# DLRM tower on one core: index spreads copied to SBUF, one interleaved TensorE order, three vector banks

**Profile.** The page is one execution under the profiler, slowest core; times in us unless marked ns, Lnnn a source line. Parts: engine busy times, 40 slices in busy tenths (PEclk is TensorE's granted clock), DMA queues, the critical chain, the costliest instruction groups (busy, mean ns, idle before and its releaser), DMA issues.

```text
span 470.9 us, 14003 instructions
## 1 busy us (share of the span) xinstructions
PE 373.0 (79%) x6304; PEld 328.3 (70%) x6304; DVE 290.1 (62%) x457; ACT 115.0 (24%) x214; POOL 252.1 (54%) x260
## 2 busy tenths in 40 slices
PE   0685761598889986998889888998899788997827
PEld 0674650586879775896779777986788677976726
DVE  3795712896729844396739854894469562973312
ACT  4223111112421142112421133114211331113403
POOL 5777777400777347760777357754776277710000
PEclk9987995699989989799999999999999998999959
DMA  6644325300225111330225112511243022400030
GB/s 215 216 147 134 91 61 149 112 0 1 59 55 165 29 37 52 123 96 0 60 53 162 33 44 59 161 46 34 53 139 81 17 57 62 154 17 4 3 109 1
DMA packets 19599, 36.42 MB, mean 77 GB/s; under 512 B 7036, under 2 KB 12884, under 8 KB 19540
## 3 DMA queue, kind: packets, MB, share of 16 engines
q0 software_dynamic: 8192, 16.79, 13.6%
q1 hardware_dynamic: 9428, 18.21, 11.7%
q10 hardware_dynamic: 1920, 0.52, 0.5%
HBM read 28.42 MB, written 7.09 MB: 75 GB/s over the span
## 4 chain that ended last, share of the span: by engine, by line
DVE 45%; PE 37%; issue 7%; ACT 5%; DMA 4%; SPq 1%; ACTq 1%; DVEq 0%
DVE onehot L629 39%; PE ps_g L387 11%; PE ps_h L397 6%; PE ps_v L367 5%; PE ps_h L398 5%; DVE vectors L639 3%; PE ps_v L351 2%; ACT vectors L512 2%; PE ps_h L415 2%; PE ps_h L429 2%; DMA staging<-in_small_tables 2%; DVE table_lo L685 1%; PE ps_v L353 1%; PE ps_i L335 1%; DMA staging<-in_w_pairs 1%
## 5 line engine op out<-in xcount | busy, mean ns | idle before, releaser
L312 POOL DMA_INDIRECT rows<-in_tbl,idx x256 | 251.9, 984 | 161.7 <-PE ps_v L367 84.2
L629 DVE TENSOR_SCALAR onehot<-ps_i,rown_sb 128x512 fp32r<-128x512 f32 x320 | 213.9, 743 | 11.7 <-PE ps_v L353 6.5
L351 PE MATMUL ps_v<-onehot,table_hi 128*128 128x256 f32 x640 | 172.1, 304 | 25.4 <-DVE onehot L629 21.5
L353 PE MATMUL ps_v<-onehot,table_lo 128*128 128x256 f32 x640 | 161.7, 287 | 0.0
L351 PEld LDWEIGHTS ps_v<-onehot,table_hi 128*128 128x128 f32 x640 | 124.7, 195 | 41.8 <-issue 23.8
L353 PEld LDWEIGHTS ps_v<-onehot,table_lo 128*128 128x128 f32 x640 | 125.0, 195 | 0.0
L512 ACT COPY vectors<-ps_v 128x512 f32<-128x512 f32 x72 | 44.9, 625 | 201.5 <-PE ps_v L353 177.3
L387 PE MATMUL ps_g<-vectors 128*32 128x27 f32 x4096 | 54.2, 197 | 24.5 <-DVE vectors L639 12.5
L387 PEld LDWEIGHTS ps_g<-vectors 128*32 128x32 f32 x4096 | 46.4, 114 | 34.6 <-issue 31.0
L639 DVE COPY vectors<-ps_v 128x512 f32<-128x512 f32 x32 | 22.1, 690 | 44.2 <-PE ps_v L367 44.2
L367 PE MATMUL ps_v<-eye_sb,rows 128*128 128x128 f32 x256 | 38.6, 290 | 12.0 <-ACT vectors L512 10.8
(11 more groups left out here) (46 smaller groups left out, 267.9 us busy)
## 6 DMA issues: line engine op xcount, KB each, us to landing
grams_out<-work SPq DMA_DIRECT2D x8, 864.0 KB, 3.8
rows<-in_tbl,idx POOLq DMA_INDIRECT x256, 2.5
staging<-in_small_tables SPq DMA_DIRECT2D x7, 512.0 KB, 3.9
work<-in_small_tables SPq DMA_DIRECT2D x3, 512.0 KB, 5.4
x<-in_dense SPq DMA_DIRECT2D x6, 128.0 KB, 2.8
work<-grams_out SPq DMA_DIRECT2D x8, 78.0 KB
work<-grams_out SPq DMA_DIRECT2D x8, 72.0 KB
staging<-in_w_dense SPq DMA_DIRECT2D x1, 512.0 KB, 5.1
```

What stands on the lines that cost most here:

```text
L312: nc.gpsimd.indirect_dma_start(rows[u][:, v, :], None, tables[f], bass.IndirectOffsetOnAxis(ap=idx[:, t, u, f:f + 1], axis=0),).then_inc(r ...
L351: nc.tensor.matmul(to, table_hi[:, l, chunk, :], a, start=chunk == 0 and h == 0, stop=False, skip_group_check=True)
L353: last = nc.tensor.matmul(to, table_lo[:, l, chunk, :], a, start=False, stop=chunk == CHUNKS - 1, skip_group_check=True)
L629: last = nc.vector.tensor_scalar(onehot[:, unit % RING, c, :, :], ps_i[pair % 2][:], rown_sb[:, chunk:chunk + 1], None, ALU.is_equal)
```

**Timings so far.**

| | before |
|---|---|
| time, median of 3 (us) | 475.15 (471.78 to 475.7) |
| the profiled execution: time, span (us) | 472.69, 470.9 |
| TensorE matmuls, busy (us) | 373.0 (79%) |
| VectorE busy | 290.1 (62%) |
| of it the 320 compares (L629) | 213.9 |
| ScalarE busy | 115.0 (24%) |
| GpSimd busy (gathers) | 252.1 (54%) |
| chain that ended last: VectorE, TensorE | 45%, 37% |
| mean granted TensorE clock | 0.937 |

**Reference program.**

```python
# B = 2048 rows, 26 embedding features, D = 128
e = jnp.stack([tbl_f[ids[:, f]] for f in range(26)], axis=1)     # tables of 1000, 1250, 12500 or 125000 rows
sd = jnp.einsum('bfd,bd->bf', e, dense)
ss = jnp.einsum('bfd,bgd->bfg', e, e)
z = jnp.concatenate([dense, sd, ss[:, iu, ju]], axis=1)          # iu, ju: pairs i < j
h = jnp.concatenate([z, dense], axis=1)                          # 607 values
h = jnp.maximum(h @ W_top1 + b_top1, 0.0)                        # 512
h = jnp.maximum(h @ W_top2 + b_top2, 0.0)                        # 256
y = h @ W_top3
```

**Change tried.** The ids that TensorE spreads into PSUM (one bank in place of two) are copied by ScalarE to an SBUF tile, `spread`, and the compares read that. The bank set free becomes a third vector bank. TensorE's order in a tile puts the transposes of half 0 and layer 1 between the five pairs, and layer 3 runs two tiles behind. The ids of the next tile's first pair are spread as soon as the last pair's lookups are issued. `W_top1` is rounded and split within the second tile, after its first compares, and the copies of products wait for the outgoing DMA alone. In the last tile two queues share the regrouping DMAs. The diff, cut to its core:

```diff
--- before.py
+++ after.py
+IN_LATER_TILES = ([0, turned_block(0, 0), 1, turned_block(0, 1), 2, turned_block(0, 2), turned_block(0, 3), 3, 4]
+                  + [turned_block(1, g) for g in range(GB)])
+V_BANKS = 3
...
-        ids_row = sb("ids_row", [NL, 2, TILE], F32R)
+        ids_row = sb("ids_row", [NL, TILE], F32R)
         pick = sb("pick", [NL, NL], F32R)
+        spread = sb("spread", [P, 2, TILE], F32)
...
-        ps_v = [psum(f"ps_v{b}", [P, 512]) for b in range(2)]
+        ps_v = [psum(f"ps_v{b}", [P, 512]) for b in range(V_BANKS)]
         ps_g = [psum(f"ps_g{b}", [P, BQ, COLUMNS]) for b in range(GRAM_BANKS)]
-        ps_i = [psum(f"ps_i{b}", [P, 2, TILE]) for b in range(2)]
+        ps_i = psum("ps_i", [P, 2, TILE])
...
+        W2, WD, W1 = NL, NL + 1, NL + 2
+
+        def regroup_out(queue, t):
+            queue.wait_ge(act_grams, 2 * t + 2)
+            queue.wait_ge(dve_grams, 2 * t + 2)
             queue.dma_start(grams_out[t], grams.rearrange("p j q -> p (j q)")).then_inc(sent, 16)
+
+        def regroup_back(queue, t, some):
+
             queue.wait_ge(sent, (t + 1) * 16)
+            if t == 0:
+                queue.wait_ge(lo_made, WD + 1)
+            else:
+                queue.wait_ge(pairs_hi_out, t)
+                queue.wait_ge(pairs_split, t)
...
+            place_free(W2)
+            sp.dma_start(staged[W2 % STAGES].rearrange("p (k n) -> p k n", k=M1), w2.rearrange("(k p) n -> p k n", p=P)
+                         ).then_inc(staged_in[W2 % STAGES], 16)
+            place_free(WD)
+            sp.dma_start(staged[WD % STAGES].rearrange("p (h n) -> p h n", h=2), w1_dense
+                         ).then_inc(staged_in[WD % STAGES], 16)
+
+            sp.wait_ge(lo_made, W2 + 1)
             for n, r in enumerate(ROWS):
                 sp.dma_start(w1_raw[FIRST[n]:FIRST[n] + r], w1_pairs[0:r, KC * n:KC * n + KC, :]).then_inc(w1_in, 16)
-
-            sp.wait_ge(lo_made, item_w2() + 1)
-            for t in range(tiles):
-                if t > 0:
-                    if t + 1 < tiles:
-                        load_looked(t + 1)
-                    grams_ready(sp, t - 1)
-                    regroup(sp, t - 1)
-                    if t + 1 < tiles:
-                        load_x(t + 1)
-                    store(t - 1)
-            grams_ready(sp, tiles - 1)
-            regroup(sp, tiles - 1)
-            store(tiles - 1)
+            for t in range(1, tiles):
+                if t + 1 < tiles:
+                    load_looked(t + 1)
+                regroup_out(sp, t - 1)
+                regroup_back(sp, t - 1, range(len(ROWS)))
+                if t >= 2:
+                    store(t - 2)
+                if t + 1 < tiles:
+                    load_x(t + 1)
+            t = tiles - 1
+            regroup_out(sp, t)
+            regroup_back(sp, t, range(0, len(ROWS), 2))
+            store(t - 1)
+            store(t)
...
+            def spread_ids(t, pair):
+
+                before = unit_number(t, pair)
                 if pair == 0:
+                    pe.wait_ge(looked_rounded, t + 1)
+                if before > 0:
+                    pe.wait_ge(spread_out, before)
                 for h in range(2):
                     l = 2 * pair + h
+                    last = nc.tensor.matmul(ps_i[:, h, :], pick[:, l:l + 1].to_broadcast([NL, P]), ids_row[:],
+                                            start=True, stop=True)
                 last.then_inc(ids_spread, 1)
 
...
+                if pair == LB - 1 and t + 1 < tiles:
+                    spread_ids(t + 1, 0)
...
+            spread_ids(0, 0)
+            for pair in range(3):
+                look_up(0, pair)
             pe.wait_ge(eye_in, 16)
-            turn(FIRST_TILE, 0)
-            lookups(FIRST_TILE, range(3, LB))
-            spread((0, 1), 0)
+            turn(0, 0, range(GB))
+            look_up(0, 3)
+            look_up(0, 4)
             pe.wait_ge(spare_zeroed, 1)
-            multiply(FIRST_TILE, 0)
-            multiply(FIRST_TILE, 1)
-            turn(FIRST_TILE, 1)
-            multiply(FIRST_TILE, 2)
-            multiply(FIRST_TILE, 3)
+            multiply(0, 0)
+            multiply(0, 1)
+            turn(0, 1, range(GB))
+            multiply(0, 2)
+            multiply(0, 3)
             for t in range(1, tiles):
-                tile, before = (0, t), (0, t - 1)
-                lookups(tile, range(LB))
-                if t + 1 < tiles:
-                    spread((0, t + 1), 0)
-                turn(tile, 0)
-                multiply(tile, 0)
+                look_up(t, 0)
+                if t >= 2:
+                    layer3(t - 2)
+                turn(t, 0, [0])
+                look_up(t, 1)
+                turn(t, 0, [1])
+                look_up(t, 2)
+                turn(t, 0, [2])
                 if t == 1:
-                    pe.wait_ge(lo_made, ITEMS)
-                layer1(before, range(0, 2))
-                multiply(tile, 1)
-                layer1(before, range(2, M1))
-                turn(tile, 1)
-                multiply(tile, 2)
-                layer2(before, range(M2))
-                multiply(tile, 3)
-                layer3(before)
-            layer1((0, tiles - 1), range(M1))
-            layer2((0, tiles - 1), range(M2))
-            layer3((0, tiles - 1))
+                    pe.wait_ge(lo_made, W1 + 1)
+                layer1(t - 1, 0)
+                turn(t, 0, [3])
+                look_up(t, 3)
+                layer1(t - 1, 1)
+                layer1(t - 1, 2)
+                look_up(t, 4)
+                layer1(t - 1, 3)
+                multiply(t, 0)
+                layer2(t - 1, 0)
+                multiply(t, 1)
+                turn(t, 1, range(GB))
+                layer2(t - 1, 1)
+                multiply(t, 2)
+                multiply(t, 3)
+            layer3(tiles - 2)
+            for m in range(M1):
+                layer1(tiles - 1, m)
+            for m in range(M2):
+                layer2(tiles - 1, m)
+            layer3(tiles - 1)
...
                 act.wait_ge(products, t * BATCHES + k + 1)
                 if t > 0:
-                    act.wait_ge(regrouped, t * MOVES * 16)
+                    act.wait_ge(sent, t * 16)
...
+            def take_spread(t, pair):
+                before = unit_number(t, pair)
+                act.wait_ge(ids_spread, before + 1)
+                if before > 0:
+                    act.wait_ge(onehot_made, before * UNITS)
+                nc.scalar.copy(spread[:], ps_i[:]).then_inc(spread_out, 1)
+
...
+                take_spread(t, 1)
+                block_out(t, 0)
+                if t >= 2:
+                    layer_out(t - 2, M1 + M2)
+                block_out(t, turned_block(0, 0))
+                take_spread(t, 2)
+                block_out(t, 1)
+                if t == 1:
+                    act.wait_ge(w1_in, 16 * len(ROWS))
+                    nc.scalar.copy(w1_hi[:], w1_raw).then_inc(hi_made, 1)
+                    act.wait_ge(small_in, 48)
+                round_x(t - 1)
+                round_pairs(t - 1)
+                take_spread(t, 3)
+                block_out(t, 2)
+                block_out(t, turned_block(0, 2))
+                layer_out(t - 1, 0)
+                take_spread(t, 4)
                 if t + 1 < tiles:
                     round_looked(t + 1)
-                turned_out(t, 0)
-                round_x(t - 1)
-                round_pairs(t - 1)
+                block_out(t, 3)
+                layer_out(t - 1, 1)
+                layer_out(t - 1, 2)
+                block_out(t, 4)
+                if t + 1 < tiles:
+                    take_spread(t + 1, 0)
+                layer_out(t - 1, 3)
                 gram_out(t, 0)
-                for m in range(M1):
-                    layer_out(t - 1, m)
-                turned_out(t, 1)
+                layer_out(t - 1, M1)
+                block_out(t, turned_block(1, 0))
+                block_out(t, turned_block(1, 2))
+                layer_out(t - 1, M1 + 1)
                 gram_out(t, 2)
-                layer_out(t - 1, M1)
-                layer_out(t - 1, M1 + 1)
-                layer_out(t - 1, M1 + M2)
             t = tiles - 1
+            layer_out(t - 1, M1 + M2)
             round_x(t)
+            regroup_back(act, t, range(1, len(ROWS), 2))
             round_pairs(t)
             for step in range(STEPS):
...
-                    last = nc.vector.tensor_scalar(onehot[:, unit % RING, c, :, :], ps_i[pair % 2][:],
+                    last = nc.vector.tensor_scalar(onehot[:, unit % RING, c, :, :], spread[:],
                                                    rown_sb[:, chunk:chunk + 1], None, ALU.is_equal)
...
+            make_onehots(1, 0)
+            gram_out(0, 1)
+            block_out(0, turned_block(1, 1))
+            block_out(0, turned_block(1, 3))
+            gram_out(0, 3)
             for t in range(1, tiles):
                 put_x(t)
```

(207 more changed lines are left out.)

157 lines of the change are left out of this document (65 added, 92 removed).

**Forecast.** VectorE was to leave the path and TensorE to bound tiles at 45 us, just above the gathers' 40 us floor. Tiles -45, start -12, tile 0 -5, tail -2: 475 - 64 = 411 us, range 392 to 434.

**After the run.** Faster: a run takes 11.1% less time than it did.

The new kernel takes 421.49 us (median of 4 runs, 419.6 to 428.92) where the one before takes 475.42; the ratio is 0.8886, 95% interval 0.8816 to 0.8955. The profiled execution of the new kernel took 428.92 us, 7 us over its median, so differences that rest on that profile alone are read with that margin.

The account below looks back on a forecast made before the run.

Parts of the forecast that it names:

- The main cause: Steady tiles' lookup stage, some 23.5 us: a chain alternating between VectorE's compares, 0.63 us each, and TensorE sets the end.
- The compare's rate: Compares of 512 columns: reading SBUF at about twice the rate per column takes 480 ns in place of 743.
- The start: Before the second tile's first compares: the wait for the last weights, whose load ends at 82.7 us, goes: -12 us.
- faster compares in the first: Tile 0: faster compares give -5 us.
- The tiles: Seven tiles, 86 to 446 us before: 45 us each in place of a mean of 51.4, -45 us.
- The work of TensorE: In each tile, TensorE's own work sums to 42 us.
- leftover waits: In each tile, waits left beside TensorE's 42 us of work bring the tile to 45 us.
- The strongest rival: Compares at double rate slow gathers by a quarter, to 50 us a tile; total about 478 us (within 1% 0.03, slower 0.02).
- The other half of that rival: Between pairs, the single spread buffer stalls VectorE; total about 478 us (within 1% 0.03, slower 0.02).
- The tail: End of the kernel: two queues in the tail give -2 us.

**Why the prediction was right, and where its steps missed.**

**Direction and size.** 411 us were forecast in a range of 392 to 434; 421.5 were measured. The gain is 54 us where 64 were said.

**The main cause.** VectorE's compares held up TensorE's lookups, and the change takes them off the path in two ways that partly stand in for each other. The ids' copy in SBUF makes a compare shorter: 482 ns, not 743. The new order spreads the compares under transposes and layers. The copy alone, in the old order, took 448.3 us (of 475.9). Four kernels, all with the smaller weights loaded early and with two vector banks, show both parts: with neither 465.0 us, with the copy 440.0, with the new order 440.4 (VectorE still 31% of the chain), with both 430.05. So the copy is worth 25.0 us in the old order and 10.4 in the new one, and the order 24.6 without the copy and 9.9 with it. The first two of the four were run apart from the others, and the kernels in the new order also have the late split and the second queue, so a us or two of this can be something else. The third bank and the rest bring the new kernel to 421.5.

Where the time lay: with the copy alone the lookup stage of a middle tile was 2.5 us shorter and the first tile's lookups ended 7.0 us sooner. TensorE's waits for copies of banks and for rounded ids, 21.7 us in the six middle tiles before, are gone in the new kernel. In the new order with two banks 2.2 us of them are left, so most of that is the order's and not the third bank's.

**The compare's rate.** Compares from SBUF were put at twice the rate per column and at 480 ns; the median is 482. This step held, though its ground was thin: a multiply of 256 columns in 354 ns beside a two-tensor operation in 422 can differ by a fixed cost as well. The sizes now at hand show the rate. From 256 to 512 columns an operation with one source in SBUF goes from 354 to 482 ns, 0.5 ns a column; two-tensor operations of 256 and 1024 columns take 422 and 1217 ns, 1.04 a column. By the Trainium skill, page "VectorE: DVE Perf Modes", section "Mode 2×_2P — use both read ports for one tensor", an operation with one source in SBUF can stream two halves of its tensor at once, also in fp32, and one from PSUM can't; the trace agrees, 743 against 482 ns.

**The start: near in sum, wrong in one reason.** 12 us were ascribed to splitting the last weights within the second tile, and 5 to faster compares in the first. The profiles show 21 us won ahead of the second tile. But with the split put back to its old place the new kernel took 425.3 us and TensorE waited only 2.7 us there. What removed the 15.5 us wait is that the two smaller weights are loaded and split ahead of the first tile's products: in the kernel before, that alone gave 8.3 us (465.0 against 473.2) and moved the second tile's start 12.5 us ahead. Faster compares did their part: with the copy alone the second tile started 9.1 us ahead (82.0 against 91.1), and with both it started at 72.4. That is 18.8 of the 21 us.

**The tiles: the term that was too large.** 45 us a tile were forecast against a mean of 51.4, so 6.4 us gained in each of seven, 45 in all. The profiles have 48.0 against 51.2 in the six middle ones, half of that, and 22.8 us in all seven. The profiled execution was 7 us longer than the median, so by the median the term is some 30 us at most. The work of TensorE was sized well, for full clock: with the new kernel's order and the weights' split in its old place, three tiles without a slow stretch took 44.5, 44.4 and 45.5 us (stretch, length, TensorE busy, granted clock, DMA share, GB/s):

```profile
166.10:210.60 44.50, 42.19 (x791) 1.00 0.30 83
210.60:255.04 44.44, 42.44 (x791) 1.00 0.29 82
255.04:300.56 45.52, 42.17 (x788) 1.00 0.29 81
```

But in the profile of the new kernel each of the six tiles starts with lookup matmuls about 0.21 us apart (1.2 GHz) before they go on 0.12 apart (2.4 GHz). There are 13 to 26 such steps a tile, 125 in all, where a tile that starts at full clock has one at most. At 0.09 us each they cost some 11 us, 2 us a tile. In the kernel before, none of the five tiles after its second started so, and its tiles at full clock took 49.3 to 50.3 us. At full clock the gain is thus some 5 us a tile. The failed step is that an estimate at full clock was set against a mean measured over tiles at both clocks, as if the new order could not run slow. The 3 us a tile of leftover waits in the forecast did come: the gaps between groups of products take 17.8 us in the six tiles.

**The gathers.** The strongest rival was that the fast compares slow the gathers by a quarter. They do slow them, by a tenth: 1084 ns in place of 984, and in the trace no middle tile waits for them, since GpSimd itself waited 15 us for TensorE over the kernel. In the first tile the cost is real. There TensorE waited 14.6 us for gathered rows (10.1 with the last weights split early, 4.5 with two vector banks, nothing with compares from PSUM). So in the new order little is left of what short compares win at the start: the second tile started at 70.2 us in the new kernel, at 65.6 with two vector banks, and at 68.0 with two banks and compares from PSUM. The other half of that rival, that the single buffer of spread ids stalls VectorE between pairs, came out small: VectorE waited 7.6 us for the copy in the whole new kernel (21.8 in the old order with the copy alone), and TensorE 0.3 us for compares.

**The tail.** Two queues for the last regrouping were to give 2 us and gave 0.4. The issues took 1.4 us in place of 2.8, but the transfers on the path took longer. The chain at the end of the new kernel (start, us, what):

```profile
402.38 4.32 DMA grams_out<-work
...
408.10 2.95 DMA work<-grams_out
```

These two took 3.49 and 2.12 us before. From the end of the last product to layer 1 it is 10.3 us, and was 10.7.

**What to carry to other kernels.**

When one engine's many operations read the same PSUM tile, one copy to SBUF by an engine with room can pay: here 5 copies of 0.58 us a tile bought 40 compares 0.26 us shorter each. Ask first which wait it shortens, for an order that hides the slow operations was worth as much here (24.6 us against 25.0), and the two together gave 35.0. And a wait for the split of some weights may come from what their load had to wait for: see what held the load before moving the split. Price TensorE's work at the clock the profile grants over whole periods, not at its best stretch.

**What the runs showed of the hardware.**

**Compares that read SBUF hold up GpSimd's gathers.** The 256 gathers were busy 251.9, 251.9 and 255.7 us in the three kernels whose compares read PSUM, and 269.4 to 277.5 us in the five whose compares read SBUF. Putting the copy alone into the kernel before moved their time from 251.9 to 270.7. (It adds ScalarE's copies too; these were not tried without the faster compares.) How it looks, in the timeline of the new kernel's first tile:

```profile
19.08 5.93 POOL L315 DMA_INDIRECT rows<-in_tbl,idx  x1 [0.31 <-issue]
...
19.36 1.22 DVE L727 TENSOR_TENSOR table_lo<-staging,table_hi 128x1024 fp32r<-128x1024 f32 x1
...
21.63 3.26 DVE L666 TENSOR_SCALAR onehot<-spread,rown_sb 128x512 fp32r<-128x512 f32 x8
```

One gather of a kind that takes 0.94 us elsewhere lasts 5.93, until 25.01, and the run of eight compares ends at 24.89. The count of gathers that fall between 20 and 40 us falls from 15, in the kernel before (GpSimd busy (gathers), granted clock, DMA share, GB/s),

```profile
20.00:40.00 20.00, 15.74 (x15) 0.91 0.62 195
```

to 11 in the new one:

```profile
20.00:40.00 20.00, 16.95 (x11) 0.79 0.46 136
```

By the Trainium skill, page "SBUF — State Buffer", section "Who interferes with whom", VectorE in a mode with two ports and GpSimd take turns at one pair of ports, and the one that comes second is blocked. The trace agrees in that this gather ended with the run of compares; it had begun 2.55 us before them, beside two splits of tables. A single long gather proves little, as one of 3.50 us is also seen in the first tile with compares from PSUM. Behind the first tile the difference is plain: in the new kernel, of the gathers that overlap a compare, the median is 1.01 us and one in ten takes 1.29 us or more; in the kernel before, both figures are 0.95. So most find a gap.

**In the new order TensorE's slow stretches lie at the start of a tile.** Lookup matmuls in the new kernel's fifth tile:

```profile
220.73 0.41 PE L355 MATMUL ps_v<-onehot,table_hi 128*128 128x256 f32 x1
220.94 0.41 PE L357 MATMUL ps_v<-onehot,table_lo 128*128 128x256 f32 x1
...
223.10 0.28 PE L357 MATMUL ps_v<-onehot,table_lo 128*128 128x256 f32 x1
223.22 0.28 PE L355 MATMUL ps_v<-onehot,table_hi 128*128 128x256 f32 x1
```

They start 0.21 us apart up to 222.4 us and 0.12 apart from 222.6 on. The granted clock of the two stretches (length, TensorE busy, clock, DMA share, GB/s) is one half, 1.2 GHz, and then full, 2.4 GHz:

```profile
217.00:222.00 5.00, 5.00 (x24) 0.50 0.65 233
223.00:228.00 5.00, 5.00 (x38) 1.00 0.50 132
```

The matmuls before were the products, with a gap of 1.6 us among the last of them. Products 2 and 3 now stand one after the other, where layer 2 stood between them before; whether that is what lowers the clock was not tried. It varies: with the same order and the last weights split early, three of the six tiles started at the full pace. The kernel before has slow stretches too, at other places: its third tile ran at a mean granted clock of 0.91 and took 54.8 us.
